# First attention: the exponentials go to PSUM, into the banks of the scores, and are summed and scaled from there

**Trace summary.** How to read it: one execution, slowest core, us unless ns; L and a number is a source line. 1 busy time by engine, 2 the same in 40 slices (tenths; PEclk the granted TensorE clock), 3 DMA queues, 4 the chain that set the end, 5 groups by cost and what they waited for, 6 DMA issues and landing times. The chain is left out here.

```text
span 2083.7 us, 40331 instructions; the slowest of 8 cores (2070.3 to 2083.7 us)
## 1 busy us (share of the span) xinstructions
PE 1664.2 (80%) x15868; PEld 1361.5 (65%) x15868; DVE 1274.8 (61%) x2660; ACT 998.1 (48%) x1765; POOL 691.5 (33%) x593
## 2 busy tenths in 40 slices
PE   5989669978899797799999999999576445336596
PEld 2656447757799597688888888888465224325484
DVE  2676567643777665578777877787213299534373
ACT  3544235647688342567666766675122122012361
POOL 4390178836888341221222222221101012111210
PEclk9999779988999897799999999999677665556598
DMA  2000023202121002112211221120300200000300
GB/s 62 2 2 2 16 115 131 108 11 77 39 84 36 6 1 52 41 62 68 67 53 62 69 67 52 63 69 24 87 1 8 74 25 13 1 11 10 85 24 19
DMA packets 49172, 93.84 MB, mean 45 GB/s; under 512 B 12949, under 2 KB 31904, under 8 KB 48986
## 3 DMA queue, kind: packets, MB, share of 16 engines
q1 hardware_dynamic: 37202, 84.83, 12.9%
q10 hardware_dynamic: 11784, 6.45, 1.3%
HBM read 91.06 MB, written 0.20 MB: 44 GB/s over the span
## 5 line engine op out<-in xcount | busy, mean ns | idle before, releaser
L2149 ACT ACTIVATE x_sc<-x_sc 125x896 f32<-125x896 f32 x216 | 207.2, 959 | 219.8 <-DVE x_sc L2217 214.7
L2034 PE MATMUL ps<-x_tok,x_sc 125*64 125x97 f32 x5184 | 273.2, 251 | 0.0
L2217 DVE TENSOR_TENSOR x_sc<-x_sc,ps 125x896 f32<-125x896 f32 x216 | 218.8, 1082 | 62.4 <-PE ps L2015 62.4
L2034 PEld LDWEIGHTS ps<-x_tok,x_sc 125*64 125x64 f32 x5184 | 234.2, 138 | 17.1 <-issue 13.1
L2109 POOL TENSOR_TENSOR x_diag<-ident,x_negmax 112x448 fp32r<-112x448 f32 x36 | 33.6, 932 | 524.2 <-DVE x_negmax L2209 524.2
L2144 ACT COPY x_sc<-ps 125x448 f32<-125x448 f32 x432 | 200.9, 560 | 10.5 <-PE ps L2002 9.1
L2000 PE MATMUL ps<-x_q_high,x_k_high 96*125 96x448 f32 x432 | 170.5, 395 | 26.2 <-ACT x_sc L2144 17.1
L2200 DVE TENSOR_TENSOR x_top<-x_top,x_sc 125x896 f32<-125x896 f32 x144 | 157.3, 1092 | 19.3 <-ACT x_sc L2144 4.9
L1464 POOL TENSOR_TENSOR f_h_low<-f_h,f_h_high 128x448 fp32r<-128x448 f32 x128 | 153.9, 1224 | 37.3 <-ACT f_h_high L1500 35.6
L2002 PE MATMUL ps<-x_q_high,x_k_low 96*125 96x448 f32 x432 | 163.4, 378 | 0.0
L2001 PE MATMUL ps<-x_q_low,x_k_high 96*125 96x448 f32 x432 | 163.2, 378 | 0.0
(11 more groups left out here) (517 smaller groups left out, 4016.2 us busy)
## 6 DMA issues: line engine op xcount, KB each, us to landing
x_tok<-in_ctx SPq DMA_DIRECT2D x36, 568.4 KB
x_kT<-in_ctxT SPq DMA_DIRECT2D x36, 562.5 KB
x_raw<-in_ctx SPq DMA_DIRECT2D x32, 568.4 KB
f_gates<-gate_rows SPq DMA_DIRECT2D x8, 896.0 KB
f_w<-in_L_ffn_ew SPq DMA_DIRECT2D x12, 256.0 KB
f_raw<-in_L_ffn_WfcT SPq DMA_DIRECT2D x10, 256.0 KB
f_raw<-in_L_ffn_WprojT SPq DMA_DIRECT2D x10, 256.0 KB
x_top_tok<-in_ctx SPq DMA_DIRECT2D x4, 568.4 KB
```

Of the source, the lines that this page charges most:

```text
L2034: last = nc.tensor.matmul(mixed_of[side(j), k, 0:DC + 1], sc[:, n % 2, c, at:at + SIDE], tok[:, n % CONTEXTS, c, :], start=(c == 0 and k = ...
L2149: nc.scalar.activation(part, part, ACT.Exp).then_inc(s["probs"], 1)
L2217: nc.vector.tensor_tensor(part, part, under(g.ps[0:LP, SHIFTS, 0:R], CE), ALU.add).then_inc(s["shifted"], 1)
```

**Old kernel.**

| what | value |
|---|---|
| time, median of 3 | 2090.7 us (2084.61 to 2122.1) |
| profiled execution, own time | 2085.44 us |
| its span, slowest core | 2083.7 us |
| PE, DVE, ACT, POOL busy | 80%, 61%, 48%, 33% |
| granted clock, slices 1 to 5 of 40 | 0.9 or more |
| DVE, sum of the exponentials from SBUF (L775), mean | 615 ns |
| ACT, exponential from SBUF to SBUF (L709), mean | 577 ns |

**Task.**

```python
def _layernorm(x, axis=-1, eps=1e-05):
    m = jnp.mean(x, axis=axis, keepdims=True)
    v = jnp.var(x, axis=axis, keepdims=True)
    return (x - m) / jnp.sqrt(v + eps)

def _L0_attn_ref(x, Wq, Wk, Wv, Wo, bo):
    ...
    q = split_heads(x @ Wq)
    k = split_heads(x @ Wk)
    v = split_heads(x @ Wv)
    scores = jnp.einsum('bhid,bhjd->bhij', q * beta, k)
    ...
    scores = jnp.where(causal, mask_value, scores)
    attn = jax.nn.softmax(scores, axis=-1)
    out = jnp.einsum('bhij,bhjd->bhid', attn, v)
    ...

...
x = x + _L0_attn_ref(_layernorm(x, axis=-1), L0_attn_Wq, L0_attn_Wk, L0_attn_Wv, L0_attn_Wo, L0_attn_bo)
x = x + _L0_xattn_ref(_layernorm(x, axis=-1), ctx_768, ...)
...
```

**Patch.** ScalarE writes the exponentials over the scores in their PSUM banks instead of in place in `a0_probs`. VectorE sums them from PSUM and scales them from PSUM into `a0_probs`. TensorE's scores of tile t wait for both scalings of tile t - 1 instead of for both of its subtractions.

```diff
--- before.py
+++ after.py
@@ -591,7 +591,7 @@
                 pe.wait_ge(s["q_kept"], featured(t))
                 pe.wait_ge(s["k_kept"], featured(t))
                 if t > 0:
-                    pe.wait_ge(s["shifted"], 2 * t)
+                    pe.wait_ge(s["probs"], 2 * t)
                 u = t // g.BT % 2
                 for j in range(2):
                     nc.tensor.matmul(scores_of(j), rows_to[:].rearrange("k b q -> k (b q)"), causal[:], start=True,
@@ -706,7 +706,7 @@
 
             def exponentials(t, j):
                 act.wait_ge(s["shifted"], 2 * t + j + 1)
-                nc.scalar.activation(probs_of(t, j), probs_of(t, j), ACT.Exp).then_inc(s["exps"], 1)
+                nc.scalar.activation(scores_of(j), probs_of(t, j), ACT.Exp).then_inc(s["exps"], 1)
 
             def keep_mix(t, n):
                 act.wait_ge(s["mixed"], 2 * t + n + 1)
@@ -772,13 +772,13 @@
 
             def total(t, j):
                 dve.wait_ge(s["exps"], 2 * t + j + 1)
-                nc.vector.tensor_reduce(sums[:, t % 2, j, :], probs_of(t, j), AX_X, ALU.add).then_inc(s["summed"], 1)
+                nc.vector.tensor_reduce(sums[:, t % 2, j, :], scores_of(j), AX_X, ALU.add).then_inc(s["summed"], 1)
 
             def scale(t, j):
                 dve.wait_ge(s["summed"], 2 * t + j + 1)
                 nc.vector.reciprocal(inverse[:, t % 2, j, :], sums[:, t % 2, j, :]).then_inc(s["inverse"], 1)
                 dve.wait_ge(s["inverse"], 2 * t + j + 1)
-                nc.vector.tensor_tensor(probs_of(t, j), probs_of(t, j), over(inverse[:, t % 2, j, :], S), ALU.mult)\
+                nc.vector.tensor_tensor(probs_of(t, j), scores_of(j), over(inverse[:, t % 2, j, :], S), ALU.mult)\
                     .then_inc(s["probs"], 1)
 
             def keep_mix(t, n):
```

**Estimate beforehand.** The prediction took TensorE to bound the first attention's loop for most of its length. 2085.4 us less 6.7 us of waits gave 2078.7 us, raised to 2081 us for possible losses and the higher median; range 2070 to 2093 us.

**Effect.** The edit hardly moved the run time (-0.45%).

| | before | after |
|---|---|---|
| time, median of 7 | 2086.55 us | 2074.18 us |
| lowest of 7 | 2078.09 us | 2072.27 us |
| ratio, with 95% interval | | 0.9955 [0.9934, 0.9976] |
| span of the profiled execution | 2083.7 us | 2072.5 us |
| DVE busy | 1274.8 us | 1260.3 us |

The ratio makes the change 0.45% faster, 9.4 us of 2086.55 us, with an interval of 5.0 to 13.8 us. The medians lie further apart, 12.4 us, because one run of before (2122.1 us) was in the chip's slower state and stands in the median, while the ratio leaves it out and compares the means of the other runs.

What follows compares the result with a forecast made beforehand.

Steps and rivals of the forecast that it cites:

- the scaling was singled out by having all its operands in SBUF: First attention's softmax: the scaling alone had operands and output all in SBUF; mean 958 ns against a median of 625 ns.
- TensorE bounds the loop: First attention, 16 tiles in the first 242 us: TensorE runs back to back and bounds most of the loop's length.
- most of VectorE's saving lies off its path: In plain tiles the last scaling is done before TensorE's transposes, so most of VectorE's saving per tile lies off the path.
- the 11 us that were forecast: VectorE time saved in the 32 scalings: 32 x (0.958 - 0.62) = about 11 us.
- the forecast's own sum: 2085.4 us of the profiled execution less 6.7 us of TensorE's waits is 2078.7 us.
- only two waits are on the path, worth 6.7 us: TensorE in the first attention: only two waits for a scaling lie on its path, 6.7 us together, one of them 2.73 us.
- the term: The 6.7 us taken off the profiled time for TensorE's two waits for a scaling.
- the remark that part of the gain may be lost to the clock: On the whole time: part of the 6.7 us gain may be lost to the clock or to later waits.
- the scores' new wait is free: Before the scores: waiting for the previous tile's scaled probabilities costs nothing, since that tile's transposes have already waited for them.
- exponentials and sums in PSUM cost little: First attention's softmax: the sum from PSUM has a mean of 620 ns, as from SBUF; the exponential keeps about the same width.
- an equal time was forecast: The exponential in the first attention was to write PSUM instead of SBUF at about the same width.
- the allowance that the forecast made: Step from 2078.7 us to 2081 us, for losses to the clock or later waits and the higher median of before.

Runs made afterwards that it cites:

- the three other kernels without any long scaling: The kernel before and the changed one, both without GpSimd's long work (ratios 0.9971 and 0.9966), and the kernel before with only the reciprocals in PSUM (0.9965).

**Why the prediction was right in the main, and which steps of it missed.**

**Main cause.** The kernel became 0.45% faster (ratio 0.9955, interval 0.9934 to 0.9976) because VectorE's scaling of the probabilities no longer reads two operands from SBUF, and so no longer waits for GpSimd, which computes the taps of a later sublayer beside this loop. Before, on the slowest core, four scalings took 2.5 to 3.6 us instead of 0.62 us, in tiles 7 and 8 of 16 (counted from 0), and TensorE stood still for 6.7 us until they were done. The first ten intervals of the loop fell from 127.0 us (median of the cores) to 118.0 us. With GpSimd's long instructions left out, the old kernel ran these intervals in 118.0 us too. With the exponentials left in SBUF and only the reciprocals put into PSUM, it again took 118.0 us. (An interval is the time between the additions to the residual of two tiles.)

The Trainium skill, "SBUF — State Buffer", section "Who interferes with whom", says that a VectorE instruction with two SBUF inputs contends with a GpSimd instruction that reads SBUF, that whichever came first keeps the shared port for its whole length, and that a VectorE instruction with at most one SBUF input, outside the two-port modes, does not contend. The traces agree. Before the change, each of the eight cores had eight scalings of over 0.7 us; each began while a GpSimd instruction with SBUF inputs was running, and all 64 ended 0.48 to 0.49 us behind its end. A multiplication issued while a scaling was at work took 2.60 us instead of 2.37 us. With one operand in PSUM all 32 scalings took 0.62 us beside the same GpSimd work.

**That the scaling was singled out by having all its operands in SBUF: the right instruction, the wrong reason.** The exponential, the sum and the reciprocal also read and wrote SBUF alone, and the sum never took more than 621 ns. The scaling was the only one with two inputs in SBUF. With its large input and its output still in SBUF and only the small factor in PSUM, no call took more than 622 ns. The prediction had the long calls at GpSimd's long work, which is right, but did not say that the second SBUF input was the condition.

**That TensorE bounds the loop: right. That most of VectorE's saving lies off its path: wrong.** In the kernel before, TensorE was busy for 43.6 of the 44 us from 60 to 104 us. (The loop ends at 248 us, not at 242 us.) VectorE's time in the scalings fell from 30.7 to 20.0 us, the 11 us that were forecast. The loop became 9.0 us shorter, so most of that time had been on the path; the forecast's own sum already put 6.7 of the 11 us there. Only in tiles 5 and 6, whose scalings took up to 1.4 us, was it hidden: TensorE shows no wait for them, since the transposes of the probabilities stand behind the values of the same tile in its order, and the loop lost 0.2 us there.

**That only two waits are on the path, worth 6.7 us: the right place, too small.** The ten intervals lost 9.0 us. In the tile with the longer wait of the slowest core, the transposes began 5.85 us after the start of the values, against 1.87 us in a plain tile (4.0 us more). Then the transposes and the projection behind them took 4.25 us until the scores began, against 2.8 us (1.4 us more). This second part is no wait in the rows of the scaling. Most of it is clock: TensorE's granted clock was at its full level of 2.4 GHz up to the wait and at the half level of 1.2 GHz in the first 2.2 us behind it:

```profile
core 5: us, PE busy (x) PEld busy (x) DVE busy (x) ACT busy (x) POOL busy (x), PEclk, DMA share, GB/s
...
146.90:150.80 3.90, 0.05 (x2) 0.00 (x0) 3.87 (x3) 0.58 (x1) 3.82 (x2) 0.97 0.00 0
150.80:153.00 2.20, 2.13 (x10) 2.13 (x11) 1.86 (x4) 0.71 (x2) 2.20 (x1) 0.50 0.00 0
153.00:155.10 2.10, 2.10 (x16) 1.99 (x14) 0.00 (x0) 0.46 (x1) 2.02 (x2) 0.77 0.00 0
155.10:158.00 2.90, 2.90 (x71) 1.81 (x70) 1.46 (x4) 0.25 (x1) 2.82 (x2) 1.00 0.02 6
```

This is the stretch of the kernel before around the longer wait; the column before the DMA share is the granted clock. The other wait of this core, 2.73 us, was followed by a full clock, and there the transposes and the projection took 3.22 us, 0.4 us more than in a plain tile. A likely reason is that the projection writes the PSUM bank of the values, which VectorE copies out only behind the late scalings: the first such copy ended at 135.91 us and the projection began at 136.01 us. No run tests it by itself. All eight cores, with two waits each:

| granted clock behind the wait | waits | their length | transposes to scores |
|---|---|---|---|
| stayed at 1.00 | 4 | 2.33 to 2.73 us | 3.22 us |
| fell to 0.50 | 12 | 2.71 to 3.94 us | 4.07 to 4.68 us |

So the slower clock cost 0.9 to 1.5 us behind 12 of 16 waits. Waits of equal length stand in both rows, so the length alone does not tell which way it goes. After the change the clock was 1.00 from 60 to 180 us on every core. On the slowest core the waits (6.7 us), the later projections (0.8 us), the clock (1.0 us) and tiles 5 and 6 (0.2 us) make up nearly all of its 8.9 us. So the term should have been 9 us and not 6.7 us, and the remark that part of the gain may be lost to the clock had the wrong sign for these tiles: the clock fell behind the waits, and that went with them.

**That the scores' new wait is free, and that exponentials and sums in PSUM cost little: right.** The sum took 620 ns as the mean from PSUM against 615 ns from SBUF. The exponential became a little shorter, 545 against 577 ns, where an equal time was forecast. Neither shows in the loop: with GpSimd's long work left out, both kernels take 118.0 us for the ten intervals.

**The time.** 2081 us was forecast, in a range of 2070 to 2093 us, and 2074.18 us measured, 6.8 us lower. The term above explains 2.3 us. Another 2.3 us is the allowance that the forecast made for losses to the clock and to later waits and for the higher median of before. The rest may lie in the last five intervals of the loop, whose length goes with the clock (10.6 us per tile on the cores at full clock, up to 13.5 us on others). Their median fell from 55.1 to 51.7 us, but they range from 48.1 to 58.0 us over the cores after, and the three other kernels without any long scaling gave 53.6 to 53.7 us in the median. Whether the change moves this part is open. That the time fell into the range says little, as an unchanged kernel (2086.55 us) would have too; the mechanism is borne out by the ten intervals.

**What to carry to other kernels.**

Where GpSimd works beside VectorE, compare the median with the maximum of each VectorE instruction that takes two SBUF operands: a median of 625 ns with a maximum of 3609 ns is waiting, not work. It is cured by moving either operand to PSUM, even the small broadcast one. Price it by the tiles where the waiting engine idles, plus the slow matmuls behind the wait: here the gain of 9.0 us lay between the waits alone, 6.7 us, and VectorE's whole saving, 10.7 us. And mind that curing only the tiles seen long lets the wait move to the next one.

**What the runs showed of the hardware that was not expected.**

- In the kernel before, 12 of 16 idle stretches of TensorE in this loop (2.71 to 3.94 us) were followed by a granted clock of 0.50, and the transposes and the projection right behind took 4.07 to 4.68 us instead of 3.22 us. The other four (2.33 us once, 2.73 us three times) left the clock at 1.00.
- The delayed scalings of the kernel before ended 0.48 to 0.49 us behind the end of the GpSimd instruction that they met, 64 of 64 over the eight cores. That is less than the 0.62 us that a scaling takes alone.
- GpSimd is held up too: its multiplication and its addition of 1024 columns took 2.60 and 2.62 us where a scaling was at work when they began, against 2.37 and 2.36 us for the same lines after the change.
- ScalarE's exponential of 128x448 took 545 ns into PSUM and 577 ns into SBUF. The Trainium skill, "ScalarE: Activation LUTs", section "Step-by-step: what each stage is for", names PSUM as the lower-latency destination of the two. These two numbers agree.
